# Query products ahead of the key products, with the query weights loaded in quarters on two queues

## The edit

- The latents of both sequences are loaded, normalised, turned and evicted first, ahead of the context of sequence 0.
- The query weights come in four quarters. Quarters 0 and 1 are issued on ScalarE's queue, beside the small tensor with the norm weights, which is now a transfer of its own; quarters 2 and 3 on SyncE's queue behind the context and ahead of the key weights.
- TensorE forms all query products ahead of the context's turning and the key products. ScalarE, VectorE and GpSimd take the queries' work in the matching places of their lists; banks and the home of `wq_h` are changed to suit. VectorE evicts the queries' low parts ahead of the norms of the second context.
- The number of warming products at the start goes from 13 to 11.

```diff
-WARM = (13, 3)
+WARM = (11, 3)
...
+            for b in range(B):
+                load_x(b)
             for r in range(CT):
                 sp.dma_start(ctx_raw[0:SR - ODD, 0, r, :],
...
-            load_x(0)
-            sp.dma_start(raw0[:, 0:LINE + C * PART], Wk_first).then_inc(wk_in[0], 16)
-            load_keys(1)
-            load_keys(2)
-            load_keys(3)
+            for f in range(2, KPARTS):
+                load_queries(f)
+            for part in range(KPARTS):
+                load_keys(part)
             load_ctx(1, 0, SR - ODD)
             load_ctx(1, SR - ODD, SR)
-            load_x(1)
-            sp.dma_start(wq[:, :, :], Wq).then_inc(wq_in, 16)
...
+                pe.wait_ge(wq_hi, f + 1)
+                if f == 0:
+                    pe.wait_ge(lat_hi_act, 1)
+                    pe.wait_ge(lat_hi_dve, 1)
+                products(wq_h, kv_h, True, False)
+                if f > 0:
+                    products(wq_h, kv_l, False, False)
                 pe.wait_ge(wq_lo, f + 1)
+                mm = products(wq_l, kv_h, False, f > 0)
                 if f == 0:
+                    pe.wait_ge(lat_lo, 1)
+                    mm = products(wq_h, kv_l, False, True)
...
             keep_clock(WARM[0])
-            turn_rows(0)
+            for b in range(B):
+                turn_latents(b)
             keep_clock(WARM[1])
+            for f in range(PAIRS // 2):
+                project_q(f)
+            turn_context(0)
             for j in range(HP):
                 keys_with_hi(0, j)
...
-                    turn_rows(1)
-            for n in range(KT):
-                project_v(0, n)
-            for f in range(PAIRS // 2):
-                project_q(f)
-            for n in range(KT, 2 * KT):
+                    turn_context(1)
+            for n in range(2 * KT):
                 project_v(0, n)
...
+            act.dma_start(small, small_in).then_inc(small_loaded, 16)
+            load_queries(0)
             act.dma_start(ctx_raw[SR - ODD:SR, 0, :, :], ctx_in[0, CT * (SR - ODD):CT * SR, :]
                           .rearrange("(p r) d -> p r d", r=CT)).then_inc(ctx_loaded[0], 16)
+            load_queries(1)
...
+            act.wait_ge(x_aggr, B)
+            act.activation(ve[0:L, :, CT], mv[0:L, :, CT, 1], ACT.Sqrt,
+                           bias=eps[0:L, 1:2], scale=1 + EPS).then_inc(x_root, 1)
+            query_weights_hi(0)
+            act.wait_ge(small_loaded, 16)
+            latents_in(kv_h).then_inc(lat_hi_act, 1)
+            latents_in(val).then_inc(lat_val_act, 1)
+            query_weights_hi(1)
+            query_weights_hi(2)
             act.wait_ge(c_aggr, CT)
             act.activation(ve[:, 0, 0:CT], mv[:, 0, 0:CT, 1], ACT.Sqrt, bias=eps[0:SR, 0:1]
                            ).then_inc(c_root, 1)
+            query_weights_hi(3)
             key_weights_hi(0)
             values_in(kv_h, 0).then_inc(kv_hi_act, 1)
             key_weights_hi(1)
             values_in(val, 0).then_inc(val_act, 1)
-            key_weights_hi(2)
-            key_weights_hi(3)
+            for f in range(PAIRS // 2):
+                queries_hi(f)
+                if f > 1:
+                    key_weights_hi(f)
...
             values_lo(0, 1)
+            for f in range(PAIRS // 2):
+                queries_lo(f)
             for r in range(CT):
                 context_stats(1, r)
...
-            pool.wait_ge(context_done, CT)
-            pool.wait_ge(latents_done, 1)
+            pool.wait_ge(latents_done, B)
+            for f in range(PAIRS // 2):
+                lo_part(wq_l[:, f, :, :], wq[:, f, :, :], wq_h[:, f, :, :], wq_hi, f + 1, wq_lo)
             for part in range(2):
                 key_weights_lo(part)
             values_lo(0, 0, val_act, 1)
             key_weights_lo(2)
             context_rstd(1)
-            latent_rstd(1)
             pool.wait_ge(context_done, B * CT)
-            pool.wait_ge(latents_done, B)
             key_weights_lo(3)
             value_weights_lo(0)
```

More of the change, by code:

```diff
@@ L33, with flamingo_block @@
 TOKENS = 4
-WARM = (13, 3)
+WARM = (11, 3)
 LINE = 64
 KPARTS = 4
-def flamingo_block(nc, x, ctx_in, Wq, Wk_first, Wk, Wv, Wo, gate_w, experts, out):
+def flamingo_block(nc, x, ctx_in, small_in, Wq, Wk, Wv, Wo, gate_w, experts, out):
     B, L, D = x.shape
     S = ctx_in.shape[1]
-    INNER = Wq.shape[2]
+    INNER = KPARTS * Wq.shape[2] // 2
     E = gate_w.shape[2]
@@ L119, in flamingo_block @@
         rows = sb(early, "rows", [P, B, CT + 1, D])
-        wq = sb(early, "wq", [P, C, INNER])
+        wq = sb(early, "wq", [P, KPARTS, C, INNER // KPARTS])
         early.close()
-        wq_h = sb(one, "wq_h", [P, C, INNER], F32R)
+        sb(one, "rows_home", [P, B * (CT + 1) * D])
         queries = ExitStack()
-        wq_l = sb(queries, "wq_l", [P, C, INNER], F32R)
+        wq_l = sb(queries, "wq_l", [P, KPARTS, C, INNER // KPARTS], F32R)
         queries.close()
@@ L209, in flamingo_block @@
         assert K_END + C * INNER <= FW
+        wq_h = w_h1[:, 0:C * INNER].rearrange("p (f c n) -> p f c n", f=KPARTS, c=C)
         def wk_raw(part):
@@ L231, in flamingo_block @@
         yb = [bank[2:4], bank[6:8]]
-        wq_in, gw_in, out_done = map(sem, ("wq_in", "gw_in", "out_done"))
+        small_loaded, gw_in, out_done = map(sem, ("small_loaded", "gw_in", "out_done"))
+        wq_in = [sem(f"wq_in{f}") for f in range(KPARTS)]
         x_in = [sem(f"x_in{b}") for b in range(B)]
@@ L243, in flamingo_block @@
         ident0, const_set, tanh_done = map(sem, ("ident0", "const_set", "tanh_done"))
-        x_stats, x_aggr, x_var, x_rstd, latents_done, context_done = map(sem, (
-            "x_stats", "x_aggr", "x_var", "x_rstd", "latents_done", "context_done"))
+        x_stats, x_aggr, x_rstd, latents_done, context_done = map(sem, (
+            "x_stats", "x_aggr", "x_rstd", "latents_done", "context_done"))
         c_stats, c_aggr, c_var, c_rstd = map(sem, ("c_stats", "c_aggr", "c_var", "c_rstd"))
@@ L248, in flamingo_block @@
         ctx_turned = sem("ctx_turned")
-        kvt_done, val_act, val_dve, kv_hi_act, kv_hi_dve, kv_lo_dve, kv_lo_pool = map(sem, (
-            "kvt_done", "val_act", "val_dve", "kv_hi_act", "kv_hi_dve", "kv_lo_dve",
-            "kv_lo_pool"))
+        latents_turned = sem("latents_turned")
+        lat_hi_act, lat_hi_dve, lat_val_act, lat_val_dve, lat_lo = map(sem, (
+            "lat_hi_act", "lat_hi_dve", "lat_val_act", "lat_val_dve", "lat_lo"))
+        val_act, val_dve, kv_hi_act, kv_hi_dve, kv_lo_dve, kv_lo_pool = map(sem, (
+            "val_act", "val_dve", "kv_hi_act", "kv_hi_dve", "kv_lo_dve", "kv_lo_pool"))
         kproj, k_hi_done, k_lo_done, vproj, v_out = map(sem, (
@@ L329, in k_bank @@
             if b == 0:
-                return (bank[4:6] + bS + bank[6:8])[j % 6]
+                return (bS + bank[6:8] + bank[4:6] + bS)[j]
             return bank[4 + (j % 2 if j < HP else 0)]
@@ L342, in turned_latents @@
         def turned_latents(b, c):
-            return bS[c][:, 0:L] if b == 0 else bT[c][:, S:SK]
+            return bS[c][:, b * L:(b + 1) * L]
         def v_bank(b, n):
             if b == 0:
-                return (bS if n < KT else bank[6:8])[n % 2]
+                return (bank[4:6] if n < KT else bank[6:8])[n % 2]
             return bV if n < KT else bank[4 + n % 2]
@@ L371, in load_keys, with load_queries @@
             def load_keys(part):
-                sp.dma_start(wk_raw(part), Wk[part - 1].rearrange("p (c n) -> p c n", c=C)
+                sp.dma_start(wk_raw(part), Wk[part].rearrange("p (c n) -> p c n", c=C)
                              ).then_inc(wk_in[part], 16)
+            def load_queries(f):
+                sp.dma_start(wq[:, f, :, :], Wq[f].rearrange("p (c n) -> p c n", c=C)
+                             ).then_inc(wq_in[f], 16)
+            for b in range(B):
+                load_x(b)
             for r in range(CT):
@@ L401, in load_expert @@
                     sp.dma_start(raw[:, cols], experts[e, :, cols]).then_inc(expert_in[e], 16)
-            sp.wait_ge(kvt_done, C * B)
+            sp.wait_ge(ctx_turned, C * B)
             sp.wait_ge(qproj, PAIRS // 2)
@@ L426, in three, with turn_latents, turn_context @@
                 return pe.matmul(out_ap, s_hi, m_lo, start=False, stop=stop)
[L428 to L435, removed]
+            def turn_latents(b):
+                pe.wait_ge(latents_done, b + 1)
+                for c in range(C):
+                    pe.transpose(turned_latents(b, c), rows[0:L, b, CT, c * P:(c + 1) * P],
+                                 ident[0:L, 0:L]).then_inc(latents_turned, 1)
+            def turn_context(b):
+                if b == 1:
+                    pe.wait_ge(q_lo_done, 2)
+                for r in range(CT):
+                    pe.wait_ge(context_done, CT * b + r + 1)
                     for c in range(C):
[L437 to L440, removed]
```

(110 more changed lines are left out.)

24 lines of the change are left out of this document (2 added, 22 removed).

## The program it belongs to

```python
def _L0_xattn_ref(x, latents, Wq, Wkv, Wo, ln1_w, ln1_b, ln2_w, ln2_b):
    xn = _layernorm(x, ln1_w, ln1_b)
    ln = _layernorm(latents, ln2_w, ln2_b)
    q = ln @ Wq
    kv_input = jnp.concatenate([xn, ln], axis=-2)
    k, v = jnp.split(kv_input @ Wkv, 2, axis=-1)
    ...
    logits = jnp.einsum('bhld,bhsd->bhls', q * scale, k * scale)
    w = jax.nn.softmax(logits.astype(jnp.float32), axis=-1).astype(logits.dtype)
    out = jnp.einsum('bhls,bhsd->bhld', w, v)
    out = out.transpose(0, 2, 1, 3).reshape(B, L, INNER)
    return out @ Wo

x = x + jnp.tanh(g_xattn[0]) * _L0_xattn_ref(ctx_1024, _layernorm(x, axis=-1), ...)
x = x + jnp.tanh(g_ffn[0]) * _L0_ffn_ref(_layernorm(x, axis=-1), ...)
```

## Where the time went without the edit

| what | before |
|---|---|
| median of 3 runs | 174.98 us (174.53 to 175.33) |
| the profiled execution's own time | 174.69 us |
| its span, slowest core | 172.9 us |
| TensorE busy | 166.4 us, 96% |
| VectorE, ScalarE, GpSimd busy | 107.1, 108.8, 72.2 us |
| first key quarter, from issue to landing | 4.9 us |
| query weights, 1024 KB, from issue to landing | 9.2 us |
| DMA engines busy, 12.70 to 16.20 us and 16.20 to 22.10 us | 1.01, 0.36 of their time |
| granted TensorE clock | 1.00 in every stretch read |

### One profiled run, no edit

The page is one execution under the profiler, slowest core; times in us unless marked ns, Lnnn a source line. Parts: engine busy times, 40 slices in busy tenths (PEclk is TensorE's granted clock), DMA queues, the critical chain, the costliest instruction groups (busy, mean ns, idle before and its releaser), DMA issues.

```text
span 172.9 us, 3530 instructions; the slowest of 8 cores (171.8 to 172.9 us)
## 1 busy us (share of the span) xinstructions
PE 166.4 (96%) x1312; PEld 141.8 (82%) x1312; DVE 107.1 (62%) x260; ACT 108.8 (63%) x237; POOL 72.2 (42%) x90
## 2 busy tenths in 40 slices
PE   6799999999999999999999899999999999999993
PEld 6668879967777777778777578859999999999993
DVE  2599753532866653355485574535899898986553
ACT  3184988355987697876475564545876876743350
POOL 2087857802799869998364333058000000000000
PEclk9999999999999999999999999999999999999999
DMA  4999170077004910000000000089999000000001
GB/s 81 254 305 311 40 225 0 0 221 293 4 0 131 349 38 0 4 0 0 0 4 0 0 6 0 4 250 311 292 325 349 14 4 0 0 4 0 4 0 53
DMA packets 3969, 16.74 MB, mean 97 GB/s; under 512 B 582, under 2 KB 1390, under 8 KB 3184
## 3 DMA queue, kind: packets, MB, share of 16 engines
q1 hardware_dynamic: 3942, 16.50, 30.2%
q10 hardware_dynamic: 10, 0.02, 0.1%
HBM read 16.29 MB, written 0.23 MB: 96 GB/s over the span
## 4 chain that ended last, share of the span: by engine, by line
PE 89%; DMA 3%; DVE 3%; ACT 2%; issue 1%; SPq 0%; POOL 0%
PE bank L424 17%; PE bank L426 16%; PE bank L425 16%; PE bank L560 8%; PE bank L603 8%; PE bank L577 8%; PE bank L476 4%; PE bank L485 4%; PE bank L468 4%; DMA ctx_raw<-in_ctx 3%; PE bank L439 1%; PE bank L766 1%; PE bank L768 1%; SPq L376 0%; PE bank L718 0%
## 5 line engine op out<-in xcount | busy, mean ns | idle before, releaser
L1122 DVE TENSOR_REDUCE nmax<-bank 112x1 f32<-112x487 f32 x32 | 19.8, 659 | 20.0 <-PE bank L560 20.0
L1443 POOL TENSOR_SCALAR prob<-prob,rinv 112x487 f32<-112x487 f32 x32 | 21.6, 690 | 23.7 <-DVE rinv L1129 23.7
L857 ACT ACTIVATE prob<-bank,nmax 112x487 f32<-112x487 f32 x32 | 21.1, 663 | 12.3 <-DVE nmax L1122 12.3
L425 PE MATMUL bank<-xnT_h,w_l 128*128 128x224 f32 (+1 forms) x94 | 25.7, 274 | 0.0
L426 PE MATMUL bank<-xnT_l,w_h 128*128 128x224 f32 (+1 forms) x94 | 25.7, 273 | 0.0
L424 PE MATMUL bank<-xnT_h,w_h 128*128 128x224 f32 (+1 forms) x94 | 25.7, 273 | 0.0
L1478 POOL TENSOR_TENSOR w_l<-raw,w_h 128x360 fp32r<-128x360 f32 x24 | 22.3, 960 | 5.4 <-ACT w_h L885 5.4
L1002 ACT ACTIVATE sl<-bank 128x224 f32<-128x224 f32 (+1 forms) x26 | 9.3, 356 | 17.3 <-PE bank L426 17.1
L426 PEld LDWEIGHTS bank<-xnT_l,w_h 128*128 128x128 f32 (+1 forms) x94 | 17.9, 190 | 0.0
L424 PEld LDWEIGHTS bank<-xnT_h,w_h 128*128 128x128 f32 (+1 forms) x94 | 17.8, 189 | 0.0
L425 PEld LDWEIGHTS bank<-xnT_h,w_l 128*128 128x128 f32 (+1 forms) x94 | 17.8, 189 | 0.0
(11 more groups left out here) (150 smaller groups left out, 413.2 us busy)
## 6 DMA issues: line engine op xcount, KB each, us to landing
raw<-in_experts SPq DMA_DIRECT2D x5, 1392.0 KB, 9.4
raw<-in_experts SPq DMA_DIRECT2D x5, 768.0 KB, 10.9
wq<-in_wq SPq DMA_DIRECT2D x1, 1024.0 KB, 9.2
raw<-in_wv SPq DMA_DIRECT2D x2, 512.0 KB, 10.5
raw<-in_wo SPq DMA_DIRECT2D x2, 512.0 KB, 6.0
raw<-in_wk SPq DMA_DIRECT2D x3, 256.0 KB, 5.8
ctx_raw<-in_ctx SPq DMA_DIRECT2D x3, 120.0 KB, 2.2
ctx_raw<-in_ctx SPq DMA_DIRECT2D x1, 360.0 KB
```

Of the source, the lines that this page charges most:

```text
L425: pe.matmul(out_ap, s_lo, m_hi, start=False, stop=False)
L857: act.activation(prob[:, n % 4, 0:SK], score_banks(b, j)[u][0:L, 0:SK], ACT.Exp, bias=nmax[:, n:n + 1], accum_out=rsum[:, n:n + 1]).then_i ...
L1122: dve.tensor_reduce(nmax[:, n:n + 1], score_banks(b, j)[u][0:L, 0:SK], AX.X, ALU.max, negate=True).then_inc(maxed, 1)
L1443: pool.tensor_scalar(prob[:, n % 4, 0:SK], prob[:, n % 4, 0:SK], rinv[:, n:n + 1], 1.0, ALU.mult, ALU.mult).then_inc(normed, 1)
```

## Measured

Slower: a run takes 0.99% more time than it did.

The changed kernel is slower: 177.0 us median of 4 executions against 174.79 us of the kernel before, ratio 1.0099 with a 95% interval of 1.0058 to 1.0140. Measured once more, together with the last experiment, it stood at 1.0070 (1.0042 to 1.0098). Executions far above the fastest of the same kernel (here one of the four of the change, at 194.49 us, in which two cores had a mean granted clock of 0.84) are left out of the ratios, and of the medians from here on.

A forecast was written before the change was run, and what follows sets the result against it. TensorE was taken as the bound, busy for 96% of the span. Value products were to start near 25.9 us against 27.7, 1.8 us won, 1.4 kept for late transfers: 173.6 us, range 172.4 to 175.2.

The forecast's parts named there:

- the sum that put the first key product at 14.2 us: Ahead of the key stage: queries end near 12.7 us, then context turning 0.75 us and exposed eviction 0.66 us.
- The first query product at 7.6 us.: Start of TensorE's query products: latents, no longer waiting for the context, turned at about 6.9 us, first product at 7.6 us.
- Four low parts from 7.1 us end at 12.3 us, so the queries end near 12.7 us.: GpSimd's low parts of the query weights, 1.27 us each, four from 7.1 us, set the end of the queries.
- the late *first* quarter: Query weights: first quarter lands near 9 us, GpSimd's chain slides two to three microseconds, second norms too; 175.9 us.
- Turning 0.75 us and eviction 0.66 us put the first key product at 14.2 us.: Between queries and keys: context turning 0.75 us and exposed eviction 0.66 us, first key product at 14.2 us.
- Eight pairs take 9.9 us.: Key stage on TensorE: eight pairs of key products take 9.9 us, besides the second context's turning of 0.75 us.
- the 1.4 us that I promised: Gain at the start of the value products: 1.8 us won, of which 1.4 kept for transfers that land late.
- A new wait of 1.1 us in the key stage.: Fourth low part of the key weights waits for the second context's norms, near 21.6 us; TensorE stalls about 1.1 us.

The follow-up runs named there:

- the last experiment: The changed kernel with key weights held back, first context normed by ScalarE and turned ahead of the last query quarter: 175.05 us, ratio 0.9998 to the kernel before.

## Looking back

### Why the prediction was wrong

I forecast 173.6 us and a gain; it took 177.0 us. The main cause of the measured outcome: with the query products in front, the turning and eviction of the first context stand open between the queries and the keys, 1.94 us on a core that met no other trouble, for a start of TensorE's useful work that is only 1.00 us earlier; the queries themselves took 0.35 us longer. Turning the context ahead of the last query quarter and norming it on ScalarE, together, took the ratio to the kernel before from 1.0099 and 1.0070 (two measurements of the change) to 1.0017 (0.9989 to 1.0045). In executions in which no core fell to a mean clock of 0.99 these two edits brought the median from 175.83 to 174.73 us, and before it was 174.72 us. With the key weights held back as well the ratio was 0.9998 (0.9971 to 1.0024). What failed in the forecast is the sum that put the first key product at 14.2 us (16.10 us on that core, 18.05 us on the slowest), most of all its term for the queries, and behind it the length of the key stage.

- **"The first query product at 7.6 us."** Late enough for the core I read (7.10 us), too early for the chip: cores 1, 2, 5 and 6 began at 8.15 to 8.64 us. And the kernel before had its first key product at 9.01 to 9.68 us on seven cores, not at the 10.26 us of the slowest, so there was less to win than I took from one core.
- **"Four low parts from 7.1 us end at 12.3 us, so the queries end near 12.7 us."** This step failed, and most: on the slowest core the queries took 4.3 us more than it gave them, and the first key product missed by 3.85 us in all. It gave the queries 5.1 us, less than the 5.35 us that the rows of before had for the same products, and it took for granted that the quarters would be there. They ended at 14.16 us on core 1 (5.70 us) and at 16.48 us on core 3 (9.38 us), where the second quarter of the query weights took 7.27 us from issue to landing, GpSimd's last three low parts ran from 10.31 to 14.17 us, and the clock fell. I named the late *first* quarter as the strongest way to the other side, at 175.9 us; it was the second that came late, and that this time lies near the measured ones is luck.
- **"Turning 0.75 us and eviction 0.66 us put the first key product at 14.2 us."** The right items, counted too small. With the turning cut in two by late norms, and the latencies between engines, they took 1.94 us on core 1. I had priced them and still counted a gain, since the other steps were too good; the sum for core 1 misses by 0.86 us (start) + 0.60 (queries) + 0.44 (turning, eviction) = 1.90 us, 16.10 against 14.2.
- **A cost that I did not see: the norms.** Three tiles took 3.03 to 3.66 us on VectorE, 1.11 us before. Before, GpSimd stood idle until the norms were done; the change drops that wait, and GpSimd's low parts, 1.29 us each, run beside them. A tile then takes 1.36 us instead of 0.41 us. In the same kernel the norms of the second context, for which GpSimd still waits, took 1.06 us for three tiles, and with the first norms moved to ScalarE the three took 1.58 us beside the same GpSimd work. The Trainium skill, page "SBUF — State Buffer", section "Who interferes with whom", says that VectorE in its two-port modes, which `tensor_scalar` can enter, and GpSimd exclude each other for a whole instruction, while ScalarE waits on neither; the traces agree, with a tile's 1.36 us close to GpSimd's 1.29 us and ScalarE's three tiles at 1.58 us. This alone cost little on the path (0.37 us on core 1), but it made the covered order useless: with turning moved ahead and the norms left on VectorE the ratio was 1.0101 (1.0057 to 1.0145). The norms on ScalarE with the order of the change gave 1.0066 (1.0030 to 1.0101), no gain that its interval shows.
- **"Eight pairs take 9.9 us."** This term was too small by itself. In the kernel before, seven pairs took 9.89 us, from the first key product to the turning of the second context, and the eighth followed behind the turning, 1.42 us more. At the pace of the later pairs, 1.33 us each, eight take 10.6 us. Being 0.7 us or more short, it made up half or more of the 1.4 us that I promised.
- **"A new wait of 1.1 us in the key stage."** It came, somewhat smaller: on core 1 the products with the fourth low part began at 25.22 us, as soon as GpSimd had it, 0.6 us behind the pace of the pairs before, and the pair ended 0.7 us late. That keys to values took 12.09 us after and 12.07 us before on this core is a balance: the start of the stage, which had small waits before, was 0.5 us shorter, and the second turning, now of six products instead of eight, 0.2 us. I had 11.7 us for the stage.
- **The clock.** In four of seven executions one core had a mean clock of 0.99. In the profiled one of them that core had waited 1.35 us, up to 10.29 us, for the second query quarter, its clock then read 0.50 from 13 to 15 us, half of full speed, and it was the slowest. Between the medians with and without such a core lie 0.86 us. It is a second cause of the median, not the main one: without it the change is still 175.83 against 174.72 us. Nor is it new: the kernel before had such a core in 8 of 41 executions (median 175.71 us), and the two edits that won the time back left one in 3 of 9.

Three things are left open. Whether holding the key weights back gains anything: with that edit alone the kernel took 175.75 us, ratio 1.0049 (1.0018 to 1.0079), which overlaps with the change itself. Why the second query quarter came late: with no key load under way it still landed at 8.26 to 9.41 us. And what GpSimd's old wait for the norms would be worth in the new order: no run put it back.

### What to carry to other kernels

Moving work to the front pays only the idle time that it fills, less the idle time that it uncovers. Here, before the change, the turning and the eviction had hidden in a stretch in which TensorE had nothing to do, and with the queries in that place they stood between two full stretches. When you count the pieces of a stage, check that the two times you subtract enclose all of them. Read from each core when the first useful product starts, not from the slowest alone, and put the last piece of the moved work behind the short dependent step so that its eviction is covered; then see that the step's own inputs are there in time. A wait that seems needless, such as GpSimd's on the norms, may keep two engines apart, so price the engine's neighbours when an edit takes it away.

### What the runs showed of the hardware

- VectorE's `tensor_scalar` from SBUF to SBUF, 125x256 in float32, took 0.41 us alone and 1.36 us in the middle of a row of GpSimd subtractions of 128x512; GpSimd's pace hardly changed (1.27 us alone, 3.86 us for three). Three such tiles took 1.06 us in the same kernel where GpSimd stood waiting for them. The three on ScalarE took 1.58 us beside GpSimd.
- A 256 KB transfer issued at 2.31 us on ScalarE's queue landed at 9.58 us on core 3, while its neighbour of the same size, issued 1.1 us earlier on the same queue, was in use at 4.79 us. With the 1 MB of key loads issued only after it had landed, it still landed at 8.26 to 9.41 us on the eight cores.
- After TensorE's wait of 1.35 us, core 3's granted clock read 0.73 in the stretch from 10.5 to 13 us and 0.50 from 13 to 15 us, and four groups of products took 3.48 us instead of 1.8. It fell to 0.50 also behind a wait of 1.62 us (12 to 14 us, core 7, turning ahead and norms on ScalarE) and one of 2.15 us (8.5 to 10.5 us, core 0, all three edits). Core 4 of the change waited 1.00 us at the same place and kept 1.00.
